# Routed experts: the threshold search in four groups of eight, three of them carried out beside the experts

**Profiler page.** The page is one execution under the profiler, slowest core; times in us unless marked ns, Lnnn a source line. Parts: engine busy times, 40 slices in busy tenths (PEclk is TensorE's granted clock), DMA queues, the critical chain, the costliest instruction groups (busy, mean ns, idle before and its releaser), DMA issues.

```text
span 1022.7 us, 21522 instructions
## 1 busy us (share of the span) xinstructions
PE 776.5 (76%) x6361; PEld 649.9 (64%) x6361; DVE 641.7 (63%) x2137; ACT 517.8 (51%) x1034; POOL 367.5 (36%) x341
## 2 busy tenths in 40 slices
PE   4599999999999999999998300027877687767662
PEld 4488988889888888888886300015655565555551
DVE  3478888888799787987887488853333233323220
ACT  0656677667766676667765565623222222222220
POOL 7122111121112111211111100026777777787874
PEclk9799999999999999999999655558777777778887
DMA  3000111021101111111101100023444444444432
GB/s 106 1 25 17 44 60 52 25 59 43 59 16 58 43 58 35 40 58 43 58 16 36 55 1 0 0 68 65 76 77 84 68 73 78 83 71 81 74 57 23
DMA packets 70493, 50.78 MB, mean 50 GB/s; under 512 B 10240, under 2 KB 66816, under 8 KB 70432
## 3 DMA queue, kind: packets, MB, share of 16 engines
q1 hardware_dynamic: 50976, 36.38, 12.2%
q0 software_dynamic: 19456, 13.74, 9.7%
HBM read 29.86 MB, written 20.23 MB: 49 GB/s over the span
## 4 chain that ended last, share of the span: by engine, by line
PE 48%; issue 17%; DVE 10%; POOL 9%; DMA 8%; ACT 6%; DVEq 1%; POOLq 0%; SPq 0%; ACTq 0%
DMA f<-token_rows,idx 7%; PE ps L819 6%; PE po L933 5%; PE pa L767 5%; PE pa L792 4%; POOL out_dram L552 4%; PE po L855 4%; ACT qb L633 3%; POOL f L542 3%; PE pst L833 3%; PE pa L799 2%; PE pc L889 2%; PE po L846 2%; PE pa L925 1%; PE pa L917 1%
## 5 line engine op out<-in xcount | busy, mean ns | idle before, releaser
L552 POOL DMA_INDIRECT out_dram<-tqk,idx x96 | 154.3, 1607 | 48.1 <-issue 38.6
L542 POOL DMA_INDIRECT f<-token_rows,idx x96 | 96.5, 1006 | 85.6 <-issue 76.9
L933 PE MATMUL po<-qb 114*128 114x128 f32 (+1 forms) x576 | 111.8, 349 | 5.3 <-ACT qb L720 5.2
L767 PE MATMUL pa<-wc,xT 128*128 128x128 f32 x768 | 104.0, 280 | 6.9 <-DMA wc<-in_L_tok_kernel_dram 6.0
L819 PE MATMUL ps<-qb,kd 128*128 128x256 f32 x384 | 101.2, 386 | 3.3 <-ACT qb L633 2.4
L933 PEld LDWEIGHTS po<-qb 114*128 114x128 f32 (+1 forms) x576 | 97.4, 248 | 8.9 <-ACT qb L720 7.4
L767 PEld LDWEIGHTS pa<-wc,xT 128*128 128x128 f32 x768 | 97.0, 196 | 7.9 <-issue 7.1
L506 POOL TENSOR_TENSOR wnorm<-wnorm,expo 128x6 f32<-128x6 f32 x16 | 21.2, 1323 | 223.5 <-DVE wnorm L1026 210.5
L855 PE MATMUL po<-vm,P 128*64 128x34 f32 x1536 | 83.6, 224 | 0.0
L917 PE MATMUL pa<-ident,f 128*128 128x128 f32 (+2 forms) x96 | 21.9, 350 | 79.6 <-DMA f<-token_rows,idx 79.5
L855 PEld LDWEIGHTS po<-vm,P 128*64 128x64 f32 x1536 | 81.8, 137 | 0.0
(11 more groups left out here) (234 smaller groups left out, 1981.7 us busy)
## 6 DMA issues: line engine op xcount, KB each, us to landing
token_rows<-row SPq DMA_DIRECT2D x16, 480.0 KB, 3.1
xT<-in_x_cols_dram SPq DMA_DIRECT2D x17, 388.0 KB, 3.6
out_dram<-h SPq DMA_DIRECT2D x16, 384.0 KB, 2.6
kd<-in_L_ffn_W_up_dram SPq DMA_DIRECT2D x32, 170.5 KB
qb<-in_L_ffn_W_down_dram SPq DMA_DIRECT2D x32, 114.0 KB
xr<-in_x_rows_dram SPq DMA_DIRECT2D x17, 192.0 KB, 3.0
qb<-in_L_ffn_W_down_dram SPq DMA_DIRECT2D x32, 56.5 KB
f<-token_rows,idx POOLq DMA_INDIRECT x96, 2.7
```

The costliest lines, as they stand in the source:

```text
L542: eng.indirect_dma_start(out=xg[0:n, e.par, t, :], out_offset=None, in_=rows[:, :], in_offset=bass.IndirectOffsetOnAxis(ap=idx[0:n, e.k, t ...
L552: eng.indirect_dma_start(out=out_rows, out_offset=bass.IndirectOffsetOnAxis(ap=idx[0:n, e.k, t:t + 1], axis=0), in_=yw[0:n, e.par, t, :], ...
L767: eng.matmul(dst, xT[:, b.par, a:a + C], wc[:, t, :], start=(t == 0), stop=False)
L933: mm = eng.matmul(p_dn[0:n, t * D:(t + 1) * D], act[:, e.par, k, SLOT0[t]:SLOT0[t] + n], wdn[:, e.k, k, :], start=(k == 0), stop=(k == 2))
```

**Starting point.**

| what | value |
|---|---|
| time, median of three | 1027.42 us (1026.72 to 1028.7) |
| the profiled execution | 1024.46 us, its span 1022.7 us |
| TensorE busy | 776.5 us, 76% |
| VectorE busy | 641.7 us, 63% |
| ScalarE busy | 517.8 us, 51% |
| GpSimd busy | 367.5 us, 36% |
| search rounds | from 587.73 us of the span on |
| mean granted TensorE clock | 0.863 of full speed |

**Task.**

```python
def _L0_ffn_ref(x, W_router, b_router, W_up, b_up, W_down, b_down):
    ...
    k = min(int(bs * C_CAP) // E, bs)
    xf = x.reshape(bs, H)
    h = xf @ W_router + b_router
    Sm = jax.nn.softmax(h, axis=-1)
    G_ek, idx_ek = jax.lax.top_k(Sm.T, k)
    tokens = xf[idx_ek]
    D_FF = W_up.shape[-1]
    tok_g = tokens.reshape(NUM_GROUPS, GROUP_SIZE, k, H)
    up = jnp.einsum('gjkh,ghf->gjkf', tok_g, W_up) + b_up[:, None, None, :]
    act = jax.nn.silu(up).reshape(E, k, D_FF)
    Eout = jnp.einsum('ekf,efh->ekh', act, W_down) + b_down[:, None, :]
    weighted = G_ek[..., None] * Eout
    y = jnp.zeros((bs, H), dtype=x.dtype).at[idx_ek.reshape(-1)].add(weighted.reshape(-1, H))
    return y.reshape(B, S, H)
```

**Change tried.** The 32 experts are divided into four groups of eight. An expert's keys of one group now fill 16 partitions, 768 keys in each. The search of the first group runs alone as before, with 480 columns on VectorE and 288 on ScalarE. The rounds of the second, third and fourth group are a fourth stage (Q) of the expert pipeline, four rounds to an expert, so that the eight experts of one group carry the 32 steps of the next group; there VectorE counts 288 columns and ScalarE 480. The count's sum and the turned thresholds move to a PSUM bank that the expert's running sum also uses, with waits that keep the two apart. The keys of the later groups are split into halves after the first search. The probabilities are stored by group. The constant matrix that sums an expert's partitions is made by 31 selections in place of 7. The loop over the experts, which ran 7 times over four experts, is written out.

```diff
-    SEG = 128 // NE
+    EGROUPS = 4
+    EG = NE // EGROUPS
+    SEG = 128 // EG
     KEYS = NP // SEG
-    DVE_KEYS = 1476
-    ACT_HALF = SEG * (KEYS - DVE_KEYS) / 2
+    DVE_ALONE, DVE_BESIDE = 480, 288
+    HALF_ALONE, HALF_BESIDE = SEG * (KEYS - DVE_ALONE) / 2, SEG * (KEYS - DVE_BESIDE) / 2
...
-        ORDER2 = [("I", "mask"), ("F", "x"), ("D", "down0"), ("I", "cnt"), ("D", "down1"), ("I", "reach"),
-                  ("D", "down2"), ("D", "out"), ("F", "up0"), ("I", "cum"), ("F", "up1"), ("I", "idx"),
-                  ("F", "up2")]
+                return self.m * EG + self.k
+
+
+
+        ORDER2 = [("I", "mask"), ("Q", "count0"), ("F", "x"), ("Q", "sum0"), ("D", "down0"), ("Q", "move0"), ("Q", "count1"),
+                  ("I", "cnt"), ("D", "down1"), ("Q", "sum1"), ("Q", "move1"), ("Q", "count2"), ("I", "reach"),
+                  ("D", "down2"), ("D", "out"), ("Q", "sum2"), ("Q", "move2"), ("F", "up0"), ("I", "cum"),
+                  ("Q", "count3"), ("F", "up1"), ("Q", "sum3"), ("I", "idx"), ("F", "up2"), ("Q", "move3"), ("Q", "end")]
         UP, DOWN = ("up0", "up1", "up2"), ("down0", "down1", "down2")
-        BEHIND = {"I": 0, "F": 2, "D": 3}
+        BEHIND = {"I": 0, "Q": 0, "F": 2, "D": 3}
...
-            for i in range(4):
-                iteration(0, i, {stage: i >= back for stage, back in BEHIND.items()})
-            with eng.Fori(1, NE // 4) as M:
-                for p in range(4):
-                    iteration(M, p, {stage: True for stage in BEHIND})
+                        part(stage, what, Expert(M, k) if k >= 0 else Expert(M - 1, k + EG))
+            for m in range(EGROUPS):
+                for p in range(EG):
+                    on = {stage: m > 0 or p >= back for stage, back in BEHIND.items()}
+                    iteration(m, p, dict(on, Q=m < EGROUPS - 1))
...
+        class Round:
+
+
+            def __init__(self, e, n):
+                self.e, self.at = e, 4 * e.k + n
+                self.high, self.tie, self.tied = self.at < HIGH_BITS, self.at == HIGH_BITS, self.at == HIGH_BITS + 1
+                self.low = self.at > HIGH_BITS + 1
+                self.over = self.at if self.at <= HIGH_BITS else self.at - 1
+                self.parity = self.over % 2 if self.high else (self.over - HIGH_BITS - 1) % 2
+
+            def steps(self, n):
+
+                before = self.at * 3 + 2 if self.high else HIGH_STEPS + 2 + 3 * (self.at - HIGH_BITS - 2)
+                return self.e.m * (HIGH_STEPS + LOW_STEPS) + (before + n)
+
+            def counts(self, n):
+                return self.e.m * ROUNDS + (self.over + n)
+
+            def threshold(self, n):
+                return self.e.m * 8 + n
+
+            def keys(self, what):
+                return what[:, bass.ds((self.e.m + 1) * KEYS, KEYS)]
...
+                for k in range(1 - SEG, SEG):
                     step(eng.affine_select(out=same_expert[:, :], in_=same_expert[:, :], compare_op=ALU.not_equal,
-                                           fill=1.0, base=NE * k, pattern=[[-1, 128]], channel_multiplier=1))
+                                           fill=1.0, base=EG * k, pattern=[[-1, 128]], channel_multiplier=1))
...
-            count_signs(high, HIGH_BITS, 0, 0)
+            count_signs(high[:, 0:KEYS], HIGH_BITS, 0)
             hold(eng, "thr_step", 2)
-            eng.activation(signs, high[:, DVE_KEYS:], ACT.Sign, scale=-1.0, bias=thr_high[:, 1:2],
-                           accum_out=sign_sum[:, :]).then_inc(S["signs_done"], 1)
+            sign_sums(high[:, DVE_ALONE:KEYS], thr_high[:, 1:2], "signs_done")
+            eng.activation(of_groups(seg_probs, EARLY, KEYS, 1), SEG_BANKS[-1].rearrange("p (g n) -> p g n", g=EGROUPS)[:, 1:, :],
+                           ACT.Relu).then_inc(S["seg_act"], 1)
             eng.wait_ge(S["keys_done"], 3)
-            count_signs(low_tied, LOW_BITS, 2 + 3 * HIGH_BITS, HIGH_BITS + 1)
+            count_signs(low_tied, LOW_BITS, HIGH_STEPS)
+
+            eng.wait_ge(S["seg_act"], BANKS)
+            rest = slice(KEYS, EGROUPS * KEYS)
+            eng.activation(high[:, rest], halves[:, rest, 1], ACT.Copy).then_inc(S["rest_done"], 1)
+            eng.activation(low[:, rest], halves[:, rest, 0], ACT.Copy).then_inc(S["rest_done"], 1)
...
+                if stage == "Q" and what[:-1] == "count":
+                    r = Round(e, int(what[-1]))
+                    if r.high or r.low:
+                        need(eng, "bit_step_b", r.steps(0))
+                        own = (r.e.m + 1) * KEYS + DVE_BESIDE
+                        sign_sums(high[:, bass.ds(own, KEYS - DVE_BESIDE)] if r.high else low_tied[:, DVE_BESIDE:KEYS],
+                                  cand[:, :], "signs_done_b")
...
+            def sum_hits(value, of=""):
+                need(eng, "hits_done" + of, value)
+                eng.matmul(p_sum, same_expert[:, :], hits[:, 0:1], start=True, stop=False, skip_group_check=True)
+                need(eng, "signs_done" + of, value)
+                eng.matmul(p_sum, half_expert[:, :], sign_sum[:, :], start=False, stop=True, skip_group_check=True
+                           ).then_inc(S["hits_ps" + of], 1)
...
+                if stage == "Q" and what[:-1] == "sum":
+                    r = Round(e, int(what[-1]))
+                    if not r.tied:
+                        sum_hits(r.counts(1), "_b")
+                if (stage, what) == ("Q", "end") and e.k == EG - 1:
+                    need(eng, "thr_step_b", e.m * 8 + 8)
+                    spread_thresholds()
...
+                    need(eng, "thr_done", e.m + 1)
+                    if not (isinstance(e.m, int) and e.m == EGROUPS - 1):
+                        r = Round(e, 2)
+                        if r.tie:
+                            need(eng, "thr_step_b", r.threshold(3))
+                        if not (r.tie or r.tied):
+                            need(eng, "bit_step_b", r.steps(2))
...
+            def first_candidate(nbits, done):
+                eng.memset(cand[:, :], float(1 << (nbits - 1)) - 0.5).then_inc(S[done], 1)
+                eng.memset(bit[:, 0:1], float(1 << (nbits - 1))).then_inc(S[done], 1)
+
+            def count_hits(keys, k, to, done):
+                n = keys.shape[1]
+                eng.tensor_scalar(seg_hits[:, 0:n], keys, cand[:, :], None, ALU.is_ge, ALU.add,
+                                  accum_out=hits[:, 0:1]).then_inc(S[done], 1)
+                eng.tensor_scalar(bit[:, 1 - k:2 - k], bit[:, k:k + 1], 0.5, None, ALU.mult).then_inc(S[to], 1)
+
+            def decide(goal, to):
+                eng.tensor_scalar(step_to[:, :], p_sum, goal, 0.5, ALU.is_ge, ALU.subtract).then_inc(S[to], 1)
+
+            def move(k, to):
+                eng.scalar_tensor_tensor(out=cand[:, :], in0=step_to[:, :], scalar=bit[:, k:k + 1], in1=cand[:, :],
+                                         op0=ALU.mult, op1=ALU.add).then_inc(S[to], 1)
...
+            def found_high(steps, before):
+                eng.tensor_copy(thr_high[:, 0:1], cand[:, :]).then_inc(S[steps], 1)
+                eng.tensor_scalar(thr_high[:, 1:2], cand[:, :], 0.5, None, ALU.add).then_inc(S[steps], 1)
+                eng.wait_ge(S[steps], before + 2)
+
+            def count_above(keys, done):
+                n = keys.shape[1]
+                eng.tensor_scalar(seg_hits[:, 0:n], keys, thr_high[:, 1:2], None, ALU.is_ge, ALU.add,
+                                  accum_out=hits[:, 0:1]).then_inc(S[done], 1)
+
+            def low_of_tied(of_high, of_low, done):
+                eng.scalar_tensor_tensor(out=low_tied, in0=of_high, scalar=thr_high[:, 0:1], in1=of_low,
+                                         op0=ALU.is_equal, op1=ALU.mult).then_inc(S[done], 1)
+
+            def low_goal(half, steps):
+                eng.tensor_scalar(target[:, 2:3], p_sum, -1.0, float(CAP) - 2 * half, ALU.mult, ALU.add
+                                  ).then_inc(S[steps], 1)
+
+            def whole_thresholds(own, steps, before, turned):
+                eng.tensor_copy(thr_high[:, 1:2], cand[:, :]).then_inc(S[steps], 1)
+                eng.wait_ge(S[steps], before + 4)
+                eng.tensor_copy(thr_bits[:, :], thr_high[:, :]).then_inc(S[steps], 1)
+                eng.wait_ge(S[steps], before + 5)
+                eng.tensor_scalar(thr_bits[:, 0:1], thr_bits[:, 0:1], 16, None, ALU.logical_shift_left).then_inc(S[steps], 1)
+                eng.wait_ge(S[steps], before + 6)
+                eng.tensor_tensor(thr_bits[:, 0:1], thr_bits[:, 0:1], thr_bits[:, 1:2], ALU.bitwise_or).then_inc(S[steps], 1)
+                eng.wait_ge(S[steps], before + 7)
+                eng.tensor_copy(thr_wide[:, :], thr_bits[0:EG, 0:1].bitcast(f32).to_broadcast([EG, C])).then_inc(S[steps], 1)
+                eng.wait_ge(S["thr_ps"], turned)
+                eng.tensor_copy(thr[:, own], p_thr).then_inc(S["thr_done"], 1)
+                eng.wait_ge(S["thr_done"], turned)
...
```

(80 more changed lines are left out.)

136 lines of the change are left out of this document (76 added, 60 removed).

**Outcome.** The edit saved 1.5% of the run time.

The changed kernel takes 1012.15 us (median of four runs, 1009.6 to 1013.83), against 1028.06 us for the kernel before in the same runs: a ratio of 0.9847, 95% interval 0.9829 to 0.9866. By this ratio it is 15.7 us, or 1.5%, faster (the medians are 15.9 us apart). The profiled execution took 1013.17 us, its span 1011.4 us.

What follows compares the result with a forecast made beforehand. The prediction took the search as bound by a serial chain of rounds and the expert loop by nearly full GpSimd, about 10.2 us an expert. Sum: 1027 - 34 + 14 + 4 + 3 = 1014 us, range 994 to 1042.

Steps and rivals of the forecast that it cites:

- The search alone: First group's search: 31 counts over 480 keys save 32 us at 1.04 ns a key, the tied pass 2.4: about 34 us.
- The steady loop: Expert loop: four rounds each in 24 experts make a chain of 10.8 us an expert against 10.2, adding 14 us.
- GpSimd's pace: Expert loop: twelve indirect transfers, 15.60 us of 20, with gaps of about 0.3 us, taken as about 10.2 us an expert.
- The closings: Ends of groups in the expert loop: closing three groups' thresholds adds about 4 us.
- The start: Beginning of the expert loop: the slower start of the first experts adds about 3 us.
- The feared other side: Expert loop becomes a serial TensorE-VectorE chain at half clock, 12.3 us an expert, 50 us added, 1050 us; slower given 0.30.

**Why the prediction was right, and which of its terms were mis-sized.**

The main cause of the measured outcome is the shorter search that runs alone. With a quarter of the keys in each partition it took 54.65 us in place of 90.07, and with no rounds beside the experts at all the kernel took 993.92 us, 33.5 us less than before by the ratio. The rounds that moved beside the experts give back 17.8 us of it. What is left is the 15.7 us gained (1028.06 to 1012.15 us).

**The search alone: 34 us forecast.** The forecast took 1.04 ns a key, from a count and a longer pass of the kernel before, over 31 counts and one tied pass. The count fell from 1.75 to 0.71 us for 996 keys less, which is that slope; the stretch shrank by 35.4 us, and the run without rounds puts the gain at 33.5 us (about 4 us either way). This held, because in that stretch each round is a serial chain in which VectorE's count ends last: its busy time fell by 35.2 us and the stretch by the same.

**The written-out loop: nothing forecast.** The kernel before with only its expert loop written out took 1.0001 of its time.

**The steady loop: 14 us forecast, too much.** The forecast had every one of 24 experts stretched from 10.2 to 10.8 us by 4.6 us more work on VectorE. VectorE's added work in the second eight experts is 3.5 us an expert ((53.42 - 25.69) / 8), since the rows of short steps overlap in part, and most of it lies in time in which VectorE had been idle: 27.7 us more of it in these eight stretched them by 3.0 us (82.33 to 85.35), or by 3.7 us against the 81.68 of the run without rounds. From the ninth expert's first gather to the thirteenth's (739.23 to 780.00) the changed kernel needed 10.2 us an expert, where the kernel before needed 10.3 (756.58 to 797.72); in the next four, up to the second closing, it needed 11.1 (780.00 to 824.58) against 10.3 (797.72 to 838.91). The 10.2 us that the forecast called GpSimd's pace is more than its own row gives: twelve transfers of 15.60 us together and twelve gaps of 0.30 us make 19.2 us for two experts, 9.6 each, so a part of the loop's 10.2 us is a wait. The Trainium skill, in Perfetto Trace Analysis, section DMA Instruction — SWDGE (GPSIMD), says that the end of such an instruction in a profile is the end of making its descriptors, and not of moving the data. The trace agrees: an expert's last gather instruction ended at 773.98 us, and TensorE was released by the landed rows at 777.94. That GpSimd mostly sets the pace fits its busy time, which did not change with the rounds (62.92 and 62.55 us in the second eight experts). Taking the second eight experts' rounds and closing away won 5.3 us; with 2 us for the closing, about 3 us remain for eight experts, 0.4 us each, against the forecast's 0.6 us. For the third eight 1.7 us are left as the remainder, closing and all, and the trace shows 83.76 us with rounds and 83.29 without.

**The closings: 4 us forecast, 6.0 us measured** by leaving all three out, with about 4 us either way, so the forecast is not refuted. The closing is 1.5 us of short steps in front of the next mask, and everything of the next expert queues behind it.

**The start: 3 us forecast, far too little.** The first experts' token lists are made with nothing to hide behind, and GpSimd, idle there, gives no cover. From the first mask to the first scatter the changed kernel needed 38.2 us, the kernel before 25.4, and the changed kernel without any rounds 26.6. The first gather came 11.0 us after the first mask in place of 5.8, the second 7.69 us after the first in place of 4.44, the first scatter 27.1 us after the first gather in place of 19.6. Without any rounds the three are 6.4, 4.44 and 20.3 us. Part of the first delay is a step that the forecast did not name: the first round's sum, which TensorE has to do ahead of the first expert's count, waits for ScalarE, and ScalarE splits the keys of the later groups until 642.32 us and then waits for a memset of GpSimd. So the count began 3.4 us after the mask in place of 0.56. TensorE's granted clock has no part in the first 8.5 of the 12.8 us lost here against the kernel before: up to the second gather its mean was 0.50 of full speed in both kernels. In the other 4.3 us, up to the first scatter, it was 0.50 with rounds and 0.71 before; how much of these is the slower clock and how much the serial order of the steps was not separated.

With the rounds and the closing of the first eight experts taken away the kernel took 1000.58 us, 10.8 us less than the changed kernel by the ratios (about 2.5 us either way). The traces give more for these eight: from the first mask to the ninth expert's first gather 98.6 us with the rounds (640.67 to 739.23), 81.2 before (675.37 to 756.58) and 84.5 in that run. One trace is one execution, though: in the run that left out only the second eight's rounds the same stretch, with the same rounds in it, took 95.0 us.

So the forecast's 14 + 4 + 3 = 21 us for the rounds stand against 17.8 us measured, with the weight moved: the steady loop was over-estimated, the start under-estimated. Laid out by groups of eight, the forecast has about 9, 6 and 6 us, and the runs give 10.8, 5.3 and 1.7. The forecast 1014 us came out close to 1012.15 us partly because these errors cancel, which is luck. The feared other side, a serial chain of 12.3 us an expert at half clock (a figure given without its sum), did not come: the second and third eight experts took 10.7 and 10.5 us each, and the granted clock there was 0.82 and 0.84, above the 0.75 and 0.77 of the kernel before. Only the start looked like it, with the clock at 0.50 up to the first scatter.

What stays open: how the cost of the rounds divides among the three groups is known to a few us only, and it is not explained why taking the first eight's rounds away won 10.8 us although their stretch of the trace had grown by 12 to 17 us. The counted columns beside the experts were worth 4.4 us where they were cut to 32; where in the loop this falls was not traced.

**What to carry to other kernels.**

A serial chain of short steps is cheapest beside a loop that another engine bounds: the work on VectorE about doubled here and stretched the second and third eight experts by 3.0 and 2.1 us of some 82, because most of it fell into waits that were already in the loop. Price such a move by stages: the steady loop by the engine that sets its pace, and the start of the pipeline and each hand-over from one group to the next by the latency of the added steps, since nothing covers them there. Here the first eight of 24 experts carried 10.8 of the 17.8 us, so starting the added rounds only when the loop's bounding engine is busy would be the next thing to try, and so would be splitting the later groups' keys before the first search ends; neither was tried here.

**What the runs showed of the hardware that was not expected.**

The counts of three lengths lie on one line: 288 columns took 509 ns, 480 columns 712 ns and 1,476 columns 1,750 ns, which is 1.04 to 1.06 ns a column and a fixed part of about 0.2 us. Of the small steps, the accumulator's read (0.09 us) and the halved bit (0.15 us) start together and before the count's recorded end: the bit began 0.43 us after a count of 0.51 us had begun (777.19 and 777.62 us in the changed kernel). A round of this kind on VectorE is thus shorter than the sum of its rows.
